# Four banks and four slots in the first stage, attention probabilities turned by VectorE and memory, one coefficient matmul for four mixer columns, tables folded in a new order

**Profile.** The page is one execution under the profiler, slowest core; times in us unless marked ns, Lnnn a source line. Parts: engine busy times, 40 slices in busy tenths (PEclk is TensorE's granted clock), DMA queues, the critical chain, the costliest instruction groups (busy, mean ns, idle before and its releaser), DMA issues.

```text
span 522.1 us, 7487 instructions
## 1 busy us (share of the span) xinstructions
PE 494.4 (95%) x2684; PEld 457.1 (88%) x2684; DVE 354.2 (68%) x845; ACT 242.0 (46%) x419; POOL 128.6 (25%) x142
## 2 busy tenths in 40 slices
PE   8869967999699999999999999999999999999995
PEld 7869967998699988899999999999998888888873
DVE  5767736664465538578696878869686793597366
ACT  1623413331332332757577685757666352153250
POOL 2156775767566710000000000000000000020350
PEclk9999996999799999999999999999999999999998
DMA  6397533665365483122322322232535834210643
GB/s 248 120 294 217 166 112 112 172 170 160 100 187 183 138 314 142 48 82 83 121 82 82 121 77 88 80 118 93 194 114 208 324 121 155 88 41 1 221 183 121
DMA packets 27349, 74.09 MB, mean 142 GB/s; under 512 B 6208, under 2 KB 10912, under 8 KB 27184
## 3 DMA queue, kind: packets, MB, share of 16 engines
q1 hardware_dynamic: 21392, 64.50, 36.6%
q0 software_dynamic: 4800, 7.97, 4.8%
q10 hardware_dynamic: 1120, 1.14, 0.7%
HBM read 69.56 MB, written 4.03 MB: 141 GB/s over the span
## 4 chain that ended last, share of the span: by engine, by line
PE 77%; DVE 7%; issue 5%; DMA 4%; ACT 3%; another core or an unknown queue 3%; SPq 1%; DVEq 0%; ACTq 0%
PE PS L1105 28%; PE PS L1115 23%; PE PS L1110 14%; PE PS L1216 3%; PE PS L1206 3%; PE PS L1196 3%; DMA raw<-weights 3%; PE PS L1152 2%; DMA raw<-conv 2%; DVE w_lo L750 2%; DVE U L801 1%; ACT w_hi L428 1%; DVE T_lo L815 1%; PE PS L1093 1%
## 5 line engine op out<-in xcount | busy, mean ns | idle before, releaser
L750 DVE TENSOR_TENSOR w_lo<-raw,w_hi 128x1024 fp32r<-128x1024 f32 x92 | 112.2, 1222 | 49.8 <-ACT w_hi L428 41.7
L428 ACT ACTIVATE w_hi<-raw 128x1024 fp32r<-128x1024 f32 x95 | 100.3, 1057 | 72.8 <-PE PS L1115 50.1
L393 POOL DMA_INDIRECT table<-evalue,where x96 | 102.4, 1066 | 51.7 <-issue 28.8
L1105 PE MATMUL PS<-xT_hi,w_hi 128*128 128x384 f32 x384 | 79.2, 349 | 16.1 <-DVE T_lo L815 14.7
L1105 PEld LDWEIGHTS PS<-xT_hi,w_hi 128*128 128x128 f32 x384 | 68.3, 194 | 18.3 <-DVE T_lo L815 15.9
L1110 PE MATMUL PS<-xT_hi,w_lo 128*128 128x384 f32 x384 | 75.2, 335 | 2.0 <-issue 2.0
L1105 PE MATMUL PS<-xT_lo,w_hi 128*128 128x384 f32 x384 | 76.8, 342 | 0.0
L1110 PEld LDWEIGHTS PS<-xT_hi,w_lo 128*128 128x128 f32 x384 | 67.9, 189 | 2.6 <-issue 2.6
L1105 PEld LDWEIGHTS PS<-xT_lo,w_hi 128*128 128x128 f32 x384 | 69.5, 194 | 0.2 <-DVE xT_lo L762 0.2
L487 ACT ACTIVATE T_hi<-PS,bias 128x384 fp32r<-128x384 f32 x24 | 13.9, 579 | 66.3 <-remote 30.1
L402 POOL DMA_DIRECT2D Q<-rows x1 | 0.6, 572 | 177.1 <-DVE q_lo L852 177.1
(11 more groups left out here) (213 smaller groups left out, 744.2 us busy)
## 6 DMA issues: line engine op xcount, KB each, us to landing
raw<-weights SPq DMA_DIRECT2D x92, 512.0 KB
U<-key_dram SPq DMA_DIRECT2D x32, 192.0 KB
table<-Q POOLq DMA_DIRECT2D x4, 576.0 KB
V<-conv SPq DMA_DIRECT2D x4, 512.0 KB, 6.0
U<-table POOLq DMA_DIRECT2D x3, 576.0 KB, 7.0
table<-evalue,where POOLq DMA_INDIRECT x96
Q<-rows POOLq DMA_DIRECT2D x1, 1536.0 KB, 8.3
U<-x POOLq DMA_DIRECT2D x1, 1536.0 KB, 7.7
```

Of the source, the lines that this page charges most:

```text
L393: pool.indirect_dma_start(tables[k % STREAMS], bass.IndirectOffsetOnAxis(ap=where[:, k:k + 1], axis=0), evalue[:, k:k + 1], None, bounds_c ...
L428: act.activation(w_hi[slot][:], raw[slot][:], ACT.Copy).then_inc(hi_ready[slot], 1)
L750: dve.tensor_tensor(w_lo[slot][:], raw[slot][:], w_hi[slot][:].bitcast(F32), ALU.subtract).then_inc(lo_ready[slot], 1)
L1105: pe.matmul(o, w_hi[slot][:, k * P:(k + 1) * P], src[part][:, k, :], start=(k == 0 and part == 0), stop=False)
```

**Old kernel.**

| | before |
|---|---|
| time, median of 3 runs | 525.14 us (524.59 to 531.4) |
| the profiled execution: its own time, its span | 523.87 us, 522.1 us |
| mean granted TensorE clock | 0.980 of full speed |
| PE busy, DVE busy, ACT busy, POOL busy | 494.4, 354.2, 242.0, 128.6 us |
| transfers | 74.09 MB, mean 142 GB/s |
| a weight remainder on DVE (L750, 128 x 1024), mean | 1222 ns (92 of them) |
| the same where its source is the mask tile's memory (L750, late, beside GpSimd), mean | 1738 ns (2 of them) |
| the same on POOL (L370), mean | 2391 ns |

**Reference program.**

```python
xn = layernorm(x)                                   # 384 x 1024
q, k, v = xn @ wq.T + bq, xn @ wk.T + bk, xn @ wv.T + bv
q2, k2, v2 = q @ wiq.T + biq, k @ wik.T + bik, v @ wiv.T + biv
mask = full((N, N), -inf); mask[src, dst] = softplus(w)[type - 1]   # last edge wins
mask.diagonal: softplus(w)[3] where it is still -inf
attn = softmax(q2_h @ k2_h.T / 8 + mask)            # per head, 16 heads
gnn = concat(attn @ v2_h) @ wo.T + bo
f = lambda t: exp(-0.5 * t * t)
c_h = sum over the 64 columns of head h of f(xn @ Wq + bq) * f(xn @ Wk + bk)
mix = (c_h * (xn @ Wv + bv)) @ Wo + bo
x2 = x + gnn + mix
e = argmin over experts of a loss of the column moments of layernorm(x2)
h = relu(ln(x2) @ down[e] + bd)
out = x2 + ln(x2) @ base_W.T + base_b + (h @ up[e] + bu) @ conv[e].T + conv_b[e]
```

**Patch.**

- First stage: four PSUM banks and four weight slots in place of two and three, splits three jobs ahead; x comes in halves on two queues, the first row tile is normalised by ScalarE ahead of the others, the warm-up is 21 matmuls and not 40, and the first job is begun with the columns that are ready. The blank tables are written earlier, and the diagonal goes into table 0 by a strided transfer.
- Tables: the edges' quarters are given to tables 1, 2, 3, 0; tables 1 to 3 are folded together before table 0 is merged in.
- Pairs: ScalarE normalises the probabilities, VectorE transposes them in 32 x 32 blocks, the blocks are written to memory and read back in turned order (four reads per head), and the high and low parts are made from the landing place in one instruction each. TensorE's 18 transposes per pair are gone; its products with the values come one pair later. GpSimd takes the values' parts and the low parts of the two outputs.
- Mixer: the columns are permuted so that one coefficient matmul pair serves four pairs; VectorE sums the features.
- End: the base and expert bias rows become two rows of the last product, and VectorE splits all eight blocks of the expert.

```diff
-WARM = 40
+WARM = 21
+FILL = 4
...
+A_SLOTS = (0, 1, 2, SLOTS + SPARE - 1)
+A_USES = [(A_SLOTS[a % 4], a // 4) for a in range(FIRST)]
+A_BANKS = (0, 1, 6, 7)
+DEPTH = len(A_SLOTS) - 1
...
-POOL_V = (0, 2, 4, 6)
...
+E_USES = [(SLOTS + n, SPARE_FIRST[n]) for n in range(SPARE)] + TAIL[16:20]
+V_USES = [(SLOTS + n, SPARE_FIRST[n] + 1) for n in range(SPARE)] + TAIL[20:23] + [(SLOTS, 2)]
...
+        blocks = U[:, 3840:3840 + NT * N]
+        landing = [U[:, 0:NT * N], U[:, 4992:4992 + NT * N]]
...
-            for r in range(JOBS):
+            def blocks_out(j, h):
+
+                sp.wait_ge(block_ready, j * 6 + 3 * h + 3)
+                if j:
+                    sp.wait_ge(turned_in[h], 64 * j)
+                sp.dma_start(turn_dram[h], blocks).then_inc(block_out, 16)
+
+            def turned_back(j, h):
+
+                sp.wait_ge(block_out, 16 * (2 * j + h + 1))
+                if h and j:
+                    sp.wait_ge(pT_ready, 2 * j)
+                for c in range(NQ):
+                    sp.dma_start(landing[h][c * QUAD:(c + 1) * QUAD, :].rearrange("j (a y) -> j a y", a=NQ),
+                                 turn_dram[h].rearrange("(a j) (c y) -> c j a y", a=NQ, c=NQ)[c]
+                                 ).then_inc(turned_in[h], 16)
...
+            for j in range(KB):
+                n = 13 + 4 * j
+                load_weights(*slot_use(n), weights[32 + n])
+                load_weights(*slot_use(n + 1), weights[33 + n])
+                blocks_out(j, 0)
+                turned_back(j, 0)
+                blocks_out(j, 1)
+                load_weights(*slot_use(n + 2), weights[34 + n])
+                turned_back(j, 1)
+                load_weights(*slot_use(n + 3), weights[35 + n])
...
+
+            pool.wait_ge(blanked, 1)
+            pool.wait_ge(w_in[A_USES[0][0]], 16)
+            for g in QUARTERS:
+                pool.dma_start(tables[g].rearrange("(t p n) o -> p t (n o)", t=NT, p=P),
+                               blank).then_inc(scattered[g], 16)
...
-            pool.wait_ge(blank_ready, 3)
-            for g in range(STREAMS):
-                pool.dma_start(tables[g].rearrange("(t p n) o -> p t (n o)", t=NT, p=P),
-                               blank[1 if g else 0]).then_inc(scattered[g], 16)
+            pool.wait_ge(prep, 7)
...
+            def mix_lo(j):
+
+                pool.wait_ge(mh_ready, j + 1)
+                high, low = (T2[c][:, j, :].rearrange(rows_of_three, t=NT) for c in range(2))
+                pool.tensor_tensor(low, raw_value(j), high.bitcast(F32),
+                                   ALU.subtract).then_inc(ml_ready, 1)
...
+            def values(j):
+
+                mine = v2_rows[:, :, j * P:(j + 1) * P].rearrange("p t (h d) -> p t h d", h=2)
+                pool.wait_ge(v_copied, 2 * NT)
+                if j:
+                    pool.wait_ge(pv_done, 2 * j)
+                pool.tensor_copy(vs[:, :, :, 0:HD], mine).then_inc(vh_ready, 1)
+                pool.wait_ge(vh_ready, j + 1)
+                pool.tensor_tensor(vs[:, :, :, HD:P], mine, vs[:, :, :, 0:HD].bitcast(F32),
+                                   ALU.subtract).then_inc(vs_ready, 1)
+
+            for j in range(KB):
+                if j >= GROUP:
...
-            for b in POOL_V:
-                split_lo(*V_USES[b])
...
+            def turned_hi(j, h):
+
+                act.wait_ge(turned_in[h], 64 * (j + 1))
+                act.wait_ge(pv_done, 2 * j + h)
+                act.activation(probT[0][:].rearrange("p m (a x) -> p a m x", a=NQ),
+                               landing[h].rearrange("p (a m x) -> p a m x", a=NQ, m=NT),
+                               ACT.Copy).then_inc(pT_hi, 1)
+
...
+                def normalise(h):
+
+                    act.wait_ge(recip_done, j * 2 + (h + 1))
+                    for t in range(NT):
+                        act.activation(prob[:, h, t, :], prob[:, h, t, :], ACT.Copy,
+                                       scale=rsum[:, h, t:t + 1]).then_inc(prob_ready, 1)
...
+                exps(1)
+                if last:
+                    split_hi(*ahead[2])
+                else:
+                    k2_hi(j + 1, rk)
+                normalise(0)
+                if j:
+                    pv_copy(j - 1, 0)
+                    turned_hi(j - 1, 1)
+                normalise(1)
+                if j >= GROUP:
+                    mix_hi(j - GROUP)
+                if j:
+
...
+                if 0 < a < FIRST + 2 - DEPTH:
+                    split_weights(*(A_USES[a + DEPTH] if a + DEPTH < FIRST else slot_use(a + DEPTH - FIRST)))
                 if m < 3:
                     dst = [T0, T1, T2][m]
                     dve.wait_ge(evac_hi, a + 1)
...
+            def fold_table(g):
+
+                dve.wait_ge(table_in[0], 16)
+                dve.wait_ge(table_in[g], 16)
                 dve.tensor_scalar(present, later[g], ABSENT, None, ALU.not_equal).then_inc(mask_step, 1)
-                dve.wait_ge(mask_step, 2 * g + 1)
+                dve.wait_ge(mask_step, 2 * g - 1)
+                dve.copy_predicated(later[0].rearrange("p t n -> p (t n)"),
+                                    present.bitcast(U32).rearrange("p t n -> p (t n)"),
+                                    later[g].rearrange("p t n -> p (t n)")).then_inc(mask_step, 1)
+                dve.wait_ge(mask_step, 2 * g)
+
+            def merge_tables():
+
+                dve.tensor_scalar(present, later[0], ABSENT, None, ALU.not_equal).then_inc(mask_step, 1)
+                dve.wait_ge(first_mask_in, 16)
+                dve.wait_ge(mask_step, 5)
                 dve.copy_predicated(mask[:].rearrange("p t n -> p (t n)"),
                                     present.bitcast(U32).rearrange("p t n -> p (t n)"),
-                                    later[g].rearrange("p t n -> p (t n)")).then_inc(mask_step, 1)
-                dve.wait_ge(mask_step, 2 * g + 2)
+                                    later[0].rearrange("p t n -> p (t n)")).then_inc(mask_step, 1)
...
+            def turned_lo(j, h):
+
+                dve.wait_ge(pT_hi, 2 * j + h + 1)
+                dve.tensor_tensor(probT[1][:].rearrange("p m (a x) -> p a m x", a=NQ),
+                                  landing[h].rearrange("p (a m x) -> p a m x", a=NQ, m=NT),
+                                  probT[0][:].rearrange("p m (a x) -> p a m x", a=NQ).bitcast(F32),
+                                  ALU.subtract).then_inc(pT_ready, 1)
...
+                def turn_blocks(h):
+
+                    dve.wait_ge(block_out, 16 * (2 * j + h))
                     for t in range(NT):
-                        dve.tensor_scalar(prob[:, h, t, :], prob[:, h, t, :], rsum[:, h, t:t + 1], None,
-                                          ALU.mult).then_inc(prob_ready, 1)
-
-                def turned_lo(h):
-                    for t in range(NT):
-                        dve.wait_ge(pT_hi, j * 6 + (3 * h + t + 1))
-                        dve.tensor_tensor(probT[1][:, t, :], PS[:, TURN_BANKS[h][t], 0:N],
-                                          probT[0][:, t, :].bitcast(F32), ALU.subtract).then_inc(pT_ready, 1)
+                        dve.wait_ge(prob_ready, j * 6 + 3 * h + t + 1)
+                        dve.transpose(blocks.rearrange("p (c m t i) -> p t m c i", c=NQ, m=NT, t=NT)[:, t],
+                                      prob[:, h, t, :].rearrange("p (m c i) -> p m c i", m=NT, c=NQ)
+                                      ).then_inc(block_ready, 1)
 
...
-                                  v2_rows[:, :, j * P:(j + 1) * P].rearrange("p t (h d) -> p t h d", h=2),
-                                  vs[:, :, :, 0:HD].bitcast(F32), ALU.subtract).then_inc(vs_ready, 1)
-                if not last:
-                    q2_lo(j + 1)
-                if j:
-                    out_lo(j - 1)
-                turned_lo(0)
...
+                if j % GROUP:
+                    dve.wait_ge(feat_exp, j + 1)
+                    if adds(j) > 1:
+                        dve.wait_ge(feat_added, adds(j) - 1)
+                    dve.tensor_tensor(feat_sum, feat_sum, sq_q.rearrange(rows_of_three, t=NT),
+                                      ALU.add).then_inc(feat_added, 1)
                 split_weights(*ahead[3])
-                dve.wait_ge(coeff_done, j + 1)
...
+            dve.tensor_copy(pc[0][BIAS_ROW:BIAS_ROW + 2, :], bias_rows).then_inc(bias_hi, 1)
+            dve.wait_ge(bias_hi, 1)
+            dve.tensor_tensor(pc[1][BIAS_ROW:BIAS_ROW + 2, :], bias_rows,
+                              pc[0][BIAS_ROW:BIAS_ROW + 2, :].bitcast(F32), ALU.subtract).then_inc(bias_ready, 1)
...
-            dve.wait_ge(convb_in, 16)
-            dve.wait_ge(res_ready, 3 * NT)
-            for t in range(NT):
-                dve.tensor_tensor(x_rows[:, t, :], x_rows[:, t, :], conv_row, ALU.add).then_inc(res_ready, 1)
             split_p(0)
...
+                        continue
```

(149 more changed lines are left out.)

550 lines of the change are left out of this document (324 added, 226 removed).

**Estimate beforehand.** The prediction took TensorE to bound nearly the whole kernel, so TensorE time removed and waits absorbed count: 525 - 17 (first stage) - 12 (pairs) - 6 (end) = 490 us, range 478 to 508.

**After the run.** Run time went down by 6.4%.

| | before | after |
|---|---|---|
| time, median of 4 runs | 524.87 us (524.27 to 531.4) | 496.62 us (490.92 to 502.49) |
| ratio, with its 95% interval | | 0.936 [0.922, 0.950] |
| profiled execution: its own time, its span | 523.87 us, 522.1 us | 498.77 us, 497.0 us |
| mean granted TensorE clock | 0.980 | 0.976 |
| PE, DVE, ACT, POOL busy, us | 494.4, 354.2, 242.0, 128.6 | 477.8, 343.3, 258.2, 154.8 |

The kernel became faster by 28.3 us at the median. Its own times differ among each other by 11.6 us (498.77, 490.92, 494.46 and 502.49 us), and that spread is part of the story. The ratio and its interval compare fast runs only, those within 1.5% of the shortest of their kernel, and of the kernel after these are the ones of 490.92 and 494.46 us, not the profiled one of 498.77 us.

What follows compares the result with a forecast made beforehand.

Steps and rivals of the forecast that it cites:

- 17 us for the first stage: First stage: 12 us of TensorE's low-part waits covered by four banks, 3 us of clock dips, 2 us of start-up.
- 12 us for the pairs: Head pairs: 12 us counted of at most 18 us from removing TensorE's transposes and some coefficient matmuls.
- 6 us for the end: End: 6 us from bias-row additions off the chain, an earlier expert's choice and VectorE doing all splits.
- The full price, 18 us: Pairs: at best 18 us, 15.7 us of transposes plus about 2 us of coefficient matmuls; pair 23.0 to about 20.7 us.
- allowance of 6 us: Pairs: part of 18 us not counted; VectorE and ScalarE at 17 to 18 us, round trip just in time.
- The rival, round trip of 8 us each way and VectorE slowed by GpSimd's new work, 534 us: Pairs: value products wait, a pair takes 27 us, 534 us in total; slower by over 2% had chance 0.02.
- the additions of the bias rows on the chain, 3.48 us: End: adding the bias rows takes 3.48 us on the chain, part of the 6 us counted.
- an earlier choice of the expert: End: the earlier addition of the base row delays the expert's choice; part of the 6 us counted.

**Why the prediction was right, and which terms of its sum were off.**

**Main cause.** The kernel became faster mostly because TensorE, which bounds the head pairs before and after, lost work there. The change moves its 18 transposes per pair to VectorE and a round trip through memory. In the profiled executions, 25.1 us apart, the stretch from the second half of v2 to the next-to-last product fell from 265.3 to 247.2 us, by 18.1 us. With 18 transposes per pair given back to TensorE and all else left as after, it grew again by 15.1 us, to 262.3 us. TensorE was busy for 264.4 of the 265.3 us, for 246.7 of the 247.2 us, and for all of the 262.3 us. The remaining 3 us fit the coefficient matmuls of six pairs (about 0.35 us each, 2.1 us) and a wait of 0.8 us for ScalarE's copy of v2, which stands in before ahead of the first pair and not in after; these two were read from the traces and not run alone.

**The forecast of 490 us, in a range from 478 to 508 us, held: 496.6 us.** It took from 525 us the sum of 17 us for the first stage, 12 us for the pairs and 6 us for the end. The profiled executions gave 1.6, 18.1 and 5.4 us; at the medians, 28.3 us apart, the first stage gave about 4.8 us by subtraction. Two terms missed by much, in opposite directions. That they nearly cancel is luck, so the sum looks better than its parts.

**The pairs: mechanism right, 12 us forecast, 18.1 us measured.** The forecast knew the full price, 18 us, and kept back 6 us because VectorE, ScalarE and the round trip seemed close to the limit. This allowance of 6 us was the mis-sized term. The round trip in it had been priced at 7.0 us per way, 14 us in all, from a table read on GpSimd's queue; here the write of one head lands in 3.9 us and each of its four reads in 2.9 us, and the three whole trips that the chain of waits shows took 7.7, 8.9 and 10.4 us. VectorE and ScalarE were sized rightly, at 17 to 18 us of a pair: in the pair that was looked at they were busy for 17.9 and 17.6 of 21 us. TensorE waited for nothing longer than 0.2 us in all pairs. The chain runs through the round trip in some pairs, but with TensorE idle for only 0.5 us in the whole stretch that costs nothing.

**The rival, round trip of 8 us each way and VectorE slowed by GpSimd's new work, 534 us, didn't come.** The weight remainder on VectorE took 1226 ns on average after, 1222 ns before, although GpSimd was busy for 33.4 us of the stretch of the pairs in place of 2.1 us. Contention does exist: at the end of the kernel before, beside GpSimd subtractions of 2.4 us, the same remainder took 2.26 and 2.56 us, and in the kernel after, behind the last pair, two beside GpSimd subtractions took 1.80 and 1.50 us. The Trainium skill, "SBUF — State Buffer", section "Who interferes with whom", says that a VectorE instruction with two SBUF inputs contends with a GpSimd instruction that reads SBUF; those rows agree. Only 3 of the 53 remainders in the stretch from the second half of v2 to the next-to-last product overlap a calculation of GpSimd, too few to be seen in the mean.

**The first stage: this step failed.** The forecast read TensorE's 14.7 us of waits for low parts as stalls of VectorE and ScalarE that two more banks would cover, and counted 17 us. The stage gave 1.6 us in the profiled executions, about 4.8 us at the medians, and about 10 us in the shortest run of after (the last two by subtraction). The waits did vanish, and 11.1 us of waits on "issue" (time in which the profile shows nothing that the engine waits for) took their place: TensorE itself issued one to three matmuls per 0.7 to 1.4 us, and the signals of its finished jobs came late, once 19 us late. In the kernel before it was the same: its longest wait for a low part, 6.3 us, stands behind a signal of TensorE that came 10.3 us after its job's end. There the other engines had only waited for TensorE's signal, and two more banks did not cover that. Of the 14.7 us only 3.1 us, at the start, were a wait for VectorE that stays when nothing stalls. The stalls come with GpSimd's 96 indirect transfers, which scatter the edges: with these left out, v2 starts at 147.9 us in place of 173.9, and in the kernel before at 156.1 in place of 175.4. With all indices set outside the table the stalls stayed (v2 at 181.6 us, 16.4 us of issue waits). So the cause lies in GpSimd's making of the transfers or in their packets, not in the cells written; which of these, and by what path it reaches TensorE, is open.

**What the banks are worth.** Without scatters, four banks against two are 9.1 us at the front of after (v2 at 147.9 against 157.0 us), nearly all from one wait of 7.7 us at the start, the rest from a lower clock behind it. The whole front of after beats that of before by 8.2 us when neither scatters. That does not make the earlier start (the shorter warm-up, the halves of x, the first job begun early) worth nothing. The second job ends at 22.9 us in after and at 25.9 us in before. With two banks TensorE then waits for a low part, until 30.6 us in after and 29.0 us in before, so the lead of 3.0 us is lost in the wait; with four it counts. So the 8.2 us are about 3 us of earlier start, 3.1 us of wait and 2 us of lower clock behind it, read from the traces; the earlier start alone was not run. With scatters the stalls ate most of it in the profiled executions: 26.0 us of them after, 19.3 us before. That after loses more than before rests on one execution each, and the one of after is the second longest of four. They also make the spread: four runs lay within 11.6 us with scatters and within 0.8 us without.

**The end: 6 us forecast, 5.4 us measured** (4.8 us between the two kernels without scatters). The forecast named two sources, the additions of the bias rows on the chain, 3.48 us, and an earlier choice of the expert. The second did not come: from the next-to-last product to the choice it is 22.8 us in both kernels (461.32 to 484.14 and 441.62 to 464.40 us), so all 5.4 us lie behind the choice. There the bias additions are gone from VectorE's chain, and so is a weight remainder of 2.56 us beside GpSimd right before them. No run took these two apart.

**To carry to other kernels.**

Before buffers are added against a wait, look at whether the engine that is waited for was itself working or waiting: here VectorE and ScalarE stood idle in the stall, "remote" and "issue" named their releasers, and TensorE's own starts were already spaced out in the middle of its jobs. Price a new transfer by a row of the same queue and shape, not by the nearest size. Where one engine is busy for the whole of a stage, the other engines can take more work (here 15 us on ScalarE and 31 us on GpSimd over the stretch of the pairs) and a chain through memory, as long as its result comes before that engine asks for it. Two changes at the same place do not add up: an earlier start is worth nothing while a wait behind it has a fixed end. And where the time of a kernel spreads by more than the effect sought, take out the source of the spread in both kernels before the stage is compared.

**What the hardware showed that was not expected.**

- While GpSimd issues indirect transfers (96 of about 1.08 us each), TensorE can fall from 14 starts in 2 us to 3, without a semaphore wait and at first at a granted clock of 1.00. The profile calls it "issue". Without the transfers there was no such gap between the first job and v2 in either kernel.
- In such a stretch the semaphore of a finished job rose up to 19 us after its last recorded matmul (90.7 and 110.06 us), and ScalarE started 0.02 us later; without the transfers both took under 0.1 us (matmuls end at 64.7 us, ScalarE starts at 64.71 us).
- Setting every index outside the table changed neither the packets of the queue (4864, against 1792 with no scatters) nor the stalls.
